# A per-channel bilinear shift built by a DRAM round trip with computed addresses instead of by matrix products

**Trace summary.** One profiled execution on the slowest core, in us unless ns is written; L12 is line 12 of the kernel. 1 busy time (PEld: TensorE's weight loads), 2 busy tenths in 40 slices (PEclk: granted clock), 3 DMA queues, 4 the chain that ended last, 5 costly groups with the idle time before them and its releaser, 6 DMA issues.

```text
span 692.7 us, 8622 instructions
## 1 busy us (share of the span) xinstructions
PE 623.1 (90%) x2812; PEld 276.1 (40%) x2812; DVE 537.4 (78%) x858; ACT 429.3 (62%) x737; POOL 384.5 (56%) x242
## 2 busy tenths in 40 slices
PE   3696888888779999999899999999999999986996
PEld 1232333322353332234334444444444444335982
DVE  6986899999943568888758788886978789685547
ACT  2478689989653453064465755757575655787772
POOL 2453777888612050219929689595959979430000
PEclk9898999999999999999979999999999999998999
DMA  8000000000006564404003040401204020200006
GB/s 326 11 0 0 1 0 0 0 0 0 0 6 155 128 170 112 92 0 92 0 16 77 1 92 0 91 2 27 66 0 92 1 30 1 31 1 0 1 1 243
DMA packets 28533, 32.36 MB, mean 47 GB/s; under 512 B 16976, under 2 KB 17104, under 8 KB 28368
## 3 DMA queue, kind: packets, MB, share of 16 engines
q1 hardware_dynamic: 27056, 27.33, 15.3%
q10 hardware_dynamic: 1440, 4.55, 2.7%
HBM read 5.83 MB, written 4.19 MB: 14 GB/s over the span
## 4 chain that ended last, share of the span: by engine, by line
PE 60%; DVE 19%; issue 8%; ACT 7%; POOL 4%; DMA 1%; DVEq 0%; POOLq 0%; ACTq 0%; SPq 0%
PE PS L1726 16%; PE PS L1713 10%; PE PS L1691 9%; PE PS L1599 6%; DVE RB L476 3%; PE PS L1680 3%; PE PS L1608 2%; PE PS L1746 2%; DVE RB L552 2%; DVE PS L544 2%; DVE RB L853 2%; DVE SM L692 1%; DVE RB L559 1%; PE PS L1853 1%; PE PS L1669 1%
## 5 line engine op out<-in xcount | busy, mean ns | idle before, releaser
L692 DVE TENSOR_REDUCE SM<-PS 128x1 f32<-128x512 f32 x256 | 164.6, 683 | 57.6 <-PE PS L1691 57.4
L1156 ACT ACTIVATE RB<-PS 128x512 f32<-128x512 f32 x256 | 138.8, 594 | 92.3 <-PE PS L1713 91.0
L1393 POOL TENSOR_TENSOR RB<-RB 128x1024 f32<-128x1024 f32 x60 | 141.5, 2378 | 7.1 <-DVE RB L721 4.8
L1713 PE MATMUL PS<-R 98*128 98x512 f32 x256 | 96.1, 454 | 1.3 <-ACT RB L1156 1.3
L1691 PE MATMUL PS<-R 96*128 96x512 f32 x256 | 87.4, 414 | 3.7 <-DVE SM L692 3.5
L1726 PE MATMUL PS<-RB 128*64 128x512 f32 x320 | 85.4, 616 | 0.0
L1713 PEld LDWEIGHTS PS<-R 98*128 98x128 f32 x256 | 39.0, 190 | 84.2 <-ACT RB L1156 53.9
L1526 PE MATMUL PS<-RA,W 128*128 (+1 forms) x128 | 63.1, 636 | 8.7 <-DVE RB L552 5.3
L1691 PEld LDWEIGHTS PS<-R 96*128 96x128 f32 x256 | 48.4, 191 | 34.8 <-DVE SM L692 19.7
L1393 POOL TENSOR_TENSOR EX<-EX,RB 128x1024 f32<-128x1024 f32 x24 | 56.5, 2372 | 0.8
L1726 PE MATMUL PS<-RB,RA 128*64 128x512 f32 x192 | 53.6, 637 | 0.0
(11 more groups left out here) (187 smaller groups left out, 1112.1 us busy)
## 6 DMA issues: line engine op xcount, KB each, us to landing
R<-WS SPq DMA_DIRECT2D x72, 128.0 KB, 2.4
X<-x SPq DMA_DIRECT2D x8, 512.0 KB, 8.1
RB<-RB SPq DMA_DIRECT2D x32, 128.0 KB, 3.9
RB<-RB ACTq DMA_DIRECT2D x14, 280.5 KB, 4.0
out<-X SPq DMA_DIRECT2D x7, 512.0 KB, 2.7
R<-R SPq DMA_DIRECT2D x20, 128.0 KB, 2.4
W<-pack SPq DMA_DIRECT2D x1, 1072.0 KB, 13.0
R<-R ACTq DMA_DIRECT2D x4, 128.0 KB, 3.3
```

Source lines behind the costliest of these rows:

```text
L692: v.tensor_reduce(MX[:, par, tile, h:h + 1], bank(2 + h), AX.X, ALU.max)\
L1156: act(slot[:, h * HALF:(h + 1) * HALF], bank(4 + h), ACT.Exp).then_inc(s["p_ready"], 1)
L1393: i = g.tensor_tensor(out, out, PT[j % SLOTS][par], ALU.add)
L1713: mm(bank(4 + h), stack(b, par, 1)[0:98, j * P:(j + 1) * P], stack(b, par, 0)[0:98, h * HALF:(h + 1) * HALF]).then_inc(s["t_mm"], 1)
```

**Timings so far.**

| | before |
|---|---|
| time, median of 3 | 692.61 us |
| profiled execution's own time | 694.53 us |
| its span | 692.7 us |
| PE busy | 623.1 us (90%) |
| DVE busy | 537.4 us (78%) |
| ACT busy | 429.3 us (62%) |
| POOL busy | 384.5 us (56%) |
| mean granted TensorE clock | 0.974 |

**Reference program.**

```python
x = x + _L0_conv_ref(_gn(x), ...)   # a selective-scan block
x = x + _L1_conv_ref(_gn(x), ...)   # a 3x3 convolution block
x = x + _L2_conv_ref(_gn(x), ...)   # attention over 1024 positions of each image
x = x + _L3_conv_ref(_gn(x), ...)   # the shift block:

def _L3_conv_ref(x, theta_s, w_dw, w_pw):
...
    xp = jnp.pad(x, ((0, 0), (0, 0), (1, 1), (1, 1)))
...
    t = -theta_s
    ft = jnp.floor(t)
    dt = t - ft
...
    y0 = jnp.clip(m[None, :] + ft[:, 0:1], 0, hp - 1)
    y1 = jnp.clip(m[None, :] + ft[:, 0:1] + 1, 0, hp - 1)
...
    z1 = xp[:, cidx, y0[:, :, None], x0[:, None, :]]
...
    s = z1 * (1 - dy) * (1 - dx) + z2 * (1 - dy) * dx + z3 * dy * (1 - dx) + z4 * dy * dx
    s = s * w_dw[None, :, None, None]
    return jnp.einsum('bchw,oc->bohw', s, w_pw)
```

**Patch.** The shift block is built anew. Each pair is normed and masked, written to a DRAM tensor whose planes have 33 columns and zeros between the planes, and read back by GpSimd's indirect DMA, whose start address per partition holds the channel's integer shift; two windows of 17 rows x 33 columns are read for each pair. The fraction is then applied: for pairs 0 to 3 in y by ScalarE and VectorE ahead of the store (function lerped) and in x by two pointwise taps on TensorE, for pairs 4 to 7 by four pointwise taps. Pairs 0 to 3 are prepared inside attention. In the attention of pairs 3 to 6 GpSimd waits for VectorE's masking pass before its own additions. In the last attention pair VectorE and GpSimd each add one of the two halves up to tile 5, and TensorE adds tiles 6 and 7 in the sum over partitions. TensorE runs matmuls on constants (`spin`) at some places in the first block and ahead of the last pointwise product. Helper functions of the old shift (transposed_out, back_out, hat_abs, distance, clear and others) are gone.

```diff
+ROW = WW + 1
+PLANE = 2 * HH * ROW
+GAP = HH * ROW
+HEAD = GAP + 64
+NPLANE = HEAD + P * PLANE + 64
+WINDOW = (HH // 2 + 1) * ROW
...
+        SCRATCH = [nc.dram_tensor("planes%d" % p, (NPLANE, 1), F32).ap() for p in range(PAIRS)]
...
-        CG = 16
-        ZEROED = (4, 8, 15, 16)
-        D = RB[:, 0:PAIRS * L].rearrange("p (c g) -> p c g", c=C)
...
+        IN_A, IN_B, IN_C, IN_D, GN1, BN1, GN2A, GN2B, GN3A, GN3B, GN3C, GN3D, GN3E = range(13)
...
+        NSTAGE = (HH + 1) * ROW
+        STAGE = RA.rearrange("p b n -> p (b n)")[:, 0:NSTAGE]
+        STAGE7 = WS.rearrange("p b n -> p (b n)")[:, 0:NSTAGE].bitcast(F32)
+        GM = RB[:, 15 * L:16 * L].rearrange("p (y x) -> p y x", y=HH)
...
+        WQ = W[:, OFF["bc0"]:OFF["bc0"] + 6 * C].rearrange("p (k c) -> p k c", k=6)
...
+        BATCHES = {GN3A: (0, 2), GN3B: (2, 4), GN3C: (4, 6), GN3D: (6, 7), GN3E: (7, 8)}
+        LERPED = 4
...
+            sp.wait_ge(s["zero_set"], 1)
+            for t in SCRATCH:
+                body = t[HEAD:HEAD + P * PLANE, :].rearrange("(p m) o -> p (m o)", p=P)
+                sp.dma_start(body[:, GAP:PLANE], ZERO[:, 0:GAP]).then_inc(s["gaps_zero"], 16)
...
+            def plane(p):
+
+                sp.wait_ge(s["plane_ready"], p + 1)
+                body = SCRATCH[p][HEAD - ROW:HEAD - ROW + P * PLANE, :].rearrange("(p m) o -> p (m o)", p=P)
+                sp.dma_start(body[:, 0:NSTAGE], staged(p)).then_inc(s["plane_last" if p in (5, 7) else "plane_out"], 16)
...
+            sp.wait_ge(s["gaps_zero"], 16 * 3 * PAIRS)
...
-            for g in range(2):
-                sp.wait_ge(s["am_zero"], ZEROED[g])
...
+            for p in range(3, PAIRS):
+                plane(p)
 
             for p in range(PAIRS - 1):
...
                 return i
...
+            def shifts():
+
+                v.wait_ge(s["theta_in"], 4 * 16)
+                link(v.tensor_scalar(TN, THETA, -1.0, 40.0, ALU.mult, ALU.min))
...
+                v.tensor_copy(COEF[:, 0:1], REST[:, 1:2])
...
             soft(0, 0)
             soft(0, 1)
...
+            v.wait_ge(s["root_done"], GN2B + 1 - GN1)
+            for q in range(3, PAIRS):
+                i = v.tensor_scalar(SH[:, q:q + 1], GS[:, q, 0:1], SC[:, q:q + 1], -1.0, ALU.mult, ALU.mult)
+            i.then_inc(s["coef_ready"], 1)
+            def masked(p):
+
+                v.wait_ge(s["coef_ready"], batch_of(p) + 1)
+                if p < LERPED:
+                    out, done = GM, "masked_in"
+                else:
+                    out, done = plane_of(staged(p))[:, 1:HH + 1, 0:WW], "plane_ready"
+                    v.wait_ge(s["pad_zero"], 2 if p in (5, 7) else 3)
+                    if p == 7:
+                        v.wait_ge(s["plane_last"], 16)
+                    elif p != 5:
+                        v.wait_ge(s["plane_out"], 64 if p == 4 else 80)
+                v.scalar_tensor_tensor(out, picture(p), GS[:, p, 0:1], SCM[:, p:p + 1, :].to_broadcast([P, HH, WW]),
...
+            def lerped(p):
+
+                v.wait_ge(s["masked_in"], p + 1)
+                v.wait_ge(s["lerp_done"], p + 1)
+                rows = plane_of(STAGE)[:, 1:HH, 0:WW]
+                v.tensor_scalar(plane_of(STAGE)[:, 0, 0:WW], GM[:, 0, :], FRAC[:, 0:1], None, ALU.mult)
+                v.scalar_tensor_tensor(rows, GM[:, 1:HH, :], FRAC[:, 0:1], rows, ALU.mult, ALU.add)\
+                    .then_inc(s["plane_ready"], 1)
+
+            side = {2: {15: lambda: means(0, 2)},
+                    3: {2: lambda: coefs_var(GN3A, 0, 2), 6: lambda: masked(0)},
+                    4: {3: lambda: lerped(0), 6: lambda: masked(1), 15: lambda: means(2, 4)},
+                    5: {2: lambda: coefs_var(GN3B, 2, 4), 3: lambda: lerped(1), 6: lambda: masked(2)},
+                    6: {3: lambda: lerped(2), 6: lambda: masked(3), 15: lambda: means(4, 6)}}
             for p in range(1, PAIRS - 1):
-                attend(p, p % 3)
-
-
-            def place(g, q):
-
-                v.wait_ge(s["am_zero"], ZEROED[g])
-                v.wait_ge(s["hat_abs"], 2 * g + 2)
-                r = slice(32 * q, 32 * q + 32)
-                for x, to in ((0, q), (WW // 2, q ^ 1)):
-                    at = 32 * to + x
-                    i = v.tensor_scalar(AM[g][1][r, :, at:at + WW // 2], HAT[1][g][r, :, x:x + WW // 2], -1.0, 0.0,
...
             def add(j):
 
                 v.wait_ge(s["p_ready"], 32 * (PAIRS - 1) + 2 * LAST[j] + 2)
-                for par in range(2):
-                    i = v.tensor_tensor(SA[1][par], SA[1][par], PT[j % SLOTS][par], ALU.add)
-                i.then_inc(s["add_dve"], 1)
+                v.tensor_tensor(SA[1][0], SA[1][0], PT[j % SLOTS][0], ALU.add).then_inc(s["add_dve"], 1)
...
+            def add3(p, h, b):
+
+                v.wait_ge(s["pw_mm"], 2 * p + h + 1)
+                v.tensor_tensor(half(X, p, h), bank(b + h), half(X, p, h), ALU.add).then_inc(s["res_done"], 1)
+
...
-            coefs_var(GN3A, 0, q)
+            lerped(3)
+            coefs_var(GN3C, 4, 6)
             for par in range(2):
...
             v.wait_ge(s["first_added"], 2 * PAIRS)
-            v.wait_ge(s["sum_mm"], 2 * PAIRS - 4)
-            for g in (2, 3):
-                distance(g, 0)
-                distance(g, 1)
+            add(2)
             for h in range(2):
                 scaled(q, h)
                 residual(q, h)
-            add(2)
-            coefs_shift(GN3A, 0, q)
+            add(3)
+            masked(4)
             end_stats(q, 0)
-            end_stats(q, 1)
-            add(3)
+            link(end_stats(q, 1))
+            one_stat(q)
+            masked(5)
             add(4)
-            for j in (5, 6, 7):
-                add(j)
+            coefs_var(GN3D, q, q + 1)
+            add(5)
+            masked(6)
             q = PAIRS - 1
             for h in range(2):
-                scaled(q, h)
-                residual(q, h)
+                v.wait_ge(s["pv_done"], 2 * CHUNKS * PAIRS - 1 + h)
+                v.wait_ge(s["rec_done"], 2 * q + h + 1)
+                link(v.tensor_tensor(bank(h), bank(h), OT[h], ALU.mult))
+                v.tensor_tensor(half(X, q, h), bank(h), half(X, q, h), ALU.add).then_inc(s["x2_done"], 1)
                 i = end_stats(q, h)
             link(i)
-            coefs_stat(q - 1, PAIRS)
-            coefs_var(GN3B, q - 1, PAIRS)
-            coefs_shift(GN3B, q - 1, PAIRS)
-            normed3(q - 1)
-
-
-            for n in range(9, 16, 2):
-                v.wait_ge(s["tr_mm"], n + 1)
-                transposed_out(v.tensor_copy, n).then_inc(s["tr_dve"], 1)
-            v.wait_ge(s["stack_in"], stacks_in(PAIRS))
-            for n in range(16):
-                v.wait_ge(s["s1_mm"], n + 1)
-                need(v, s["s2_mm"], n - 1)
-                v.tensor_copy(D1[n % 2], bank(n % 2)).then_inc(s["s1_copied"], 1)
-                if n in (1, 2, 3, 4, 7, 8, 9, 10):
-                    place(2 + n // 7, n - 1 if n < 7 else n - 7)
-
-            def add3(p):
-
-                v.wait_ge(s["pw_mm"], 2 * p + 2)
-                n = 4 + 2 * (p % 2)
+            one_stat(q)
+            add3(0, 0, 2)
+            coefs_var(GN3E, q, PAIRS)
+            add3(0, 1, 2)
+            masked(q)
+            for p, b in ((1, 4), (2, 2), (3, 4), (4, 2), (5, 0), (6, 4), (7, 6)):
                 for h in range(2):
-                    xs = half(X, p, h).rearrange("p (y k x) -> p y k x", k=2, x=WW // 2)
-                    new = PS[:, n:n + 2, h * HALF // 2:(h + 1) * HALF // 2].rearrange("p k (y x) -> p y k x", x=WW // 2)
-                    v.tensor_tensor(xs, new, xs, ALU.add).then_inc(s["res_done"], 1)
-
-            for n in range(1, 16, 2):
-                v.wait_ge(s["bk_mm"], n + 1)
-                back_out(v.tensor_copy, n).then_inc(s["bk_dve"], 1)
-                if n >= 9:
-                    add3((n - 9) // 2)
-            for p in range(4, PAIRS):
...
+            def weighted(k):
+
+                a.wait_ge(s["shift_done"], 1)
+                for par, of in enumerate((OF_A, OF_B)):
+                    own = W[of, OFF["wpw"] + par * C:OFF["wpw"] + (par + 1) * C]
+                    act(WQ[of, k, :], own, ACT.Identity, scale=COEF[of, k:k + 1]).then_inc(s["taps3_done"], 1)
...
+            def masks(nth):
+
+                lo, hi = BATCHES[nth]
+                root(nth, lo, hi)
+                a.wait_ge(s["root_done"], nth + 1 - GN1)
+                for p in range(lo, hi):
+                    i = act(SCM[:, p, :], MASK, ACT.Identity, scale=SC[:, p:p + 1])
+                i.then_inc(s["coef_ready"], 1)
+
+            def lerp(p):
+
+                a.wait_ge(s["pad_zero"], 1)
+                a.wait_ge(s["masked_in"], p + 1)
+                need(a, s["plane_out"], 16 * p)
+                act(plane_of(STAGE)[:, 1:HH + 1, 0:WW], GM, ACT.Identity, scale=REST[:, 0:1])\
+                    .then_inc(s["lerp_done"], 1)
...
```

(235 more changed lines are left out.)

244 lines of the change are left out of this document (92 added, 152 removed).

**Predicted.** After attention, TensorE's pointwise taps and the last pair's round trip were to bound the kernel. A 28 us gain there from 692.7 us, with plus 4 us in attention and 4 us back in the first block cancelling, gave 664 us, range 652 to 677.

**After the run.** Run time went down by 3.1%.

The changed kernel took 670.72 us (median of 4 runs, 666.89 to 673.29) against 692.59 us before: ratio 0.9689, 95% interval 0.9656 to 0.9721, so 3.1% faster. The forecast was 664 us.

The account below looks back on a forecast made before the run.

Parts of the forecast that it names:

- 28 us off behind attention's last pair: After attention: pairs 0 to 6 leave the chain, TensorE's taps and the last pair's round trip remain; gain 28 us.
- That end: From the sums' end near 628 us: taps, waits, last addition and store, ending the kernel at about 665 us.
- the 20 taps: After attention on TensorE: the 20 units not hidden, four quadrant products each at 1.15 us, take 23 us.
- the waits and filling around them: Around the taps: tail products, group statistics, banks and filling matmuls, about 9 us.
- The last pair's round trip: After attention: masking 1.3 us, store near 2.7 us and gather 5 us fit beside TensorE's work.
- The end of the sums: Last attention pair: split additions, six gathers issued first and three-tile sums end near 628 us, 6 us later.
- The first block: Clock 0.87 between 20 and 60 us: filling gives back some 4 us net of its matmuls and shift arithmetic.
- Attention: Inside attention: four maskings and lerps of 1.3 us each and the holding of GpSimd add 4 us.
- Making GpSimd wait for VectorE's masking before its own additions: Inside attention: this holding disturbs the order, counted with the maskings and lerps in plus 4 us.
- The way to the other side: GpSimd's gathers before its last additions: 16 at about 5 us each line up over 80 us, ending near 700 us.

**Why the forecast was right, and which of its terms were not.**

**The account as a whole.** The forecast took 28 us off behind attention's last pair and let 4 us lost in attention and 4 us gained in the first block cancel. Measured from the traces, the stretch behind the last pair's first sum is 34.8 us shorter (100.2 to 65.4 us; a "first sum" is VectorE's first addition of exponential tiles of a pair), attention ahead of it 6.5 us longer and the first block 4.3 us longer. The gain was thus 6.8 us larger than forecast and the rest 10.8 us worse. That the time came within 7 us of the forecast is in part luck: the two misses are of opposite sign.

**The main cause.** The kernel is faster because the shift behind attention takes 32 us instead of 67: from the end of the last sums over partitions to the last addition, 621.8 to 688.8 us before and 633.0 to 665.2 after. The old shift made transposes, two matrix products per channel and the copies between them for all pairs behind one another; the new one leaves 20 taps (products of one pair with one set of weights, each about 1 us) on TensorE behind the last pair's residual and statistics, and one round trip through DRAM that fits beside them. That TensorE bounds this end was shown by leaving out the 80 filling matmuls ahead of the last product: from the last pair's first sum to the last addition it took 56.5 us instead of 61.9, 5.5 us less, for 4.6 us of matmuls and 0.9 us of a clock that did not fall (1.00 against 0.83 from 640 to 650 us), and TensorE had no idle time ahead of its last product.

**That end, forecast.** The forecast put 37 us from the end of the sums over partitions to the end of the program; it took 35.7 (632.98 to 668.7). The mechanism was right and the total near, but two parts missed in opposite directions: the 20 taps took 19.3 us, not 23, since in a run of them one takes 0.98 or 0.90 us and not the 1.15 of a single one before; and the waits and filling around them took 12.1 us, not 9: 7.6 for the last pair's residual and statistics, and 4.6 for the filling matmuls, which could be had back. The last pair's round trip took 12.2 us where the forecast's parts make 9, and still fitted.

**The end of the sums: a term mis-sized.** The forecast put them 6 us later because of the split additions, the gathers that GpSimd issues first and the three tiles in the sum; from the last pair's first sum on, the stretch grew by 0.4 us. A pair has 14 additions of exponential tiles. Before, VectorE made all of the last pair's and ended them 27.4 us behind the first sum; after, VectorE made six and GpSimd four, TensorE took the last two tiles, and the last addition ended at 24.1 us; an indirect DMA (a transfer that GpSimd issues with an address for each partition) held GpSimd for only 1.0 to 1.7 us. That gave back what the longer sum cost: from the last addition to the end of the sums it took 1.9 us before and 5.7 after, with TensorE busy for 29.8 of the 30 us from 600 to 630. Yet the sums ended at 633 and not at 628, since what lies ahead of them had come 10.8 us later.

**The first block: the step that failed.** The forecast had it 4 us shorter, "filling raises it and gives back some 4 us net of its own matmuls and the shift arithmetic". The first attention sum came 4.3 us later. The filling (matmuls on constants that raise TensorE's granted clock, from 0.87 to 1.00 between 20 and 60 us) is worth about 2 us: without it the kernel took 672.79 us, and the first sum came 1.8 us later. But the shift arithmetic, VectorE's 20 small instructions that turn the shifts into addresses and weights, was on the path: with it moved from the first block to the start of the convolution the first sum came 7.6 us earlier and the kernel took 661.90 us. The forecast gave it no term of its own. Most of its instructions take 0.15 to 0.3 us, but it held VectorE for 7.1 us (63.5 to 70.6) because four of them took 1.1 to 1.2 us, each until a GpSimd instruction ended, and the product of GpSimd that VectorE's next large pass needs was there at 64.7. Of the 7.6 us, 6.2 are this hold; the other 1.4 go with TensorE, which sat idle for 7.5 us instead of 1.6 and then ran at a granted clock of 0.91 instead of 1.00 from 60 to 100 us.

**Attention: right in sign, mis-sized and made otherwise.** The forecast was 4 us longer. From the first sum of pair 0 to that of pair 1 it was 6.0 us shorter, and the six such steps behind it were 12.5 us longer, +6.5 together. The gain of 6.0 was not foreseen. Before, VectorE normed a picture for 2.93 us between two maxima, from 339.9 us; the windows around it in the kernel before show what followed (busy us of PE, PEld, DVE, ACT, POOL, then the granted clock, the DMA share and GB/s):

```profile
335.00:340.00 5.00, 5.00 (x28) 2.17 (x24) 3.47 (x9) 3.50 (x8) 4.84 (x4) 1.00 0.00 0
340.00:345.00 5.00, 3.01 (x16) 1.52 (x16) 4.71 (x5) 2.16 (x4) 5.00 (x2) 0.82 0.00 0
345.00:350.00 5.00, 5.00 (x16) 1.54 (x14) 1.87 (x3) 1.09 (x2) 1.21 (x2) 0.50 0.00 0
350.00:355.00 5.00, 5.00 (x16) 1.52 (x12) 1.05 (x2) 2.98 (x6) 0.00 (x0) 0.65 0.01 3
355.00:360.00 5.00, 5.00 (x22) 2.03 (x20) 4.79 (x8) 4.26 (x8) 0.54 (x1) 1.00 0.00 0
```

TensorE sat idle for 2.0 us, then the clock fell to half, 1.2 GHz, and the matmuls took twice as long for about 10 us. Most of the 6.0 us is this clock: in the trace without the filling ahead of the last product, a fall of the same length between 530 and 550 us (0.79 and 0.70) made a later step 4.7 us longer. The change gives that pass to ScalarE (1.24 us); TensorE was busy 9.5 of the 10 us from 340 to 350, the clock stayed at 1.00, and it did so in all seven traces of the changed kernel and its variants (40.93 to 40.98 us for this step), with and without filling in the first block. That the pass is the cause is argued from the traces; it was not put back alone.

The longer steps have two shown causes. To square the group norm's means, ScalarE waited 2.6 us for VectorE's statistics ahead of a copy that TensorE needed; with the squares behind that copy, at the start of the next pair, three steps fell by 1.4 us each and the kernel took 663.74 us. The forecast had no term for this wait. And the length of the masking and interpolation passes of pairs 0 to 3 is worth 3.2 us: with them cut to two rows or one the kernel took 664.09 us, part of which is a clock that did not fall. A fall of the clock in the changed kernel's trace is 1.6 us, and 3.4 us of the 12.5 stay open. Making GpSimd wait for VectorE's masking before its own additions, which the forecast counted among the costs, is worth nothing either way: without that wait the kernel took 670.62 us against 670.72.

**The way to the other side.** Gathers that take 5 us of GpSimd's time each were the danger named, with 700 us as the outcome; they took 1.0 to 1.7.

**What to carry to other kernels.**

Data movement that depends on a channel can be put into addresses of a DRAM round trip; its latency costs nothing as long as another engine has work for it, and then that engine's length is the price. An instruction slipped between others costs what the engine waits in it, not only its own length: look for the engine beside which it takes longer, and for a copy behind it that a busier engine needs. Give every piece of added work a term of its own, however small its instructions: here 20 of them cost 6 to 8 us. In one trace a stall of 2 us on TensorE came with a step 6 us longer, so judge every pass that is inserted by what TensorE does meanwhile.

**What the runs showed of the hardware.**

Some small instructions of VectorE took as long as GpSimd's beside them. The four long ones of the shift arithmetic ended at 64.71, 65.95, 67.30 and 68.65 us; the changed kernel's timeline of GpSimd at that place:

```profile
63.42 1.27 POOL L1382 TENSOR_TENSOR RB<-RB,RA 128x512 f32<-128x512 f32 x1
64.64 1.27 POOL L1379 TENSOR_TENSOR RB<-RB 128x512 f32<-128x512 f32 x1
66.00 1.28 POOL L1380 TENSOR_TENSOR RB<-RB 128x512 f32<-128x512 f32 x1
67.36 1.28 POOL L1382 TENSOR_TENSOR RB<-RB,RA 128x512 f32<-128x512 f32 x1
```

These end at 64.69, 65.91, 67.28 and 68.64. An instruction on 128 partitions x 2 elements thus took about seven times the 0.16 us of its neighbours; three of the four read a single tensor (two with constants, one a conversion from integers), the fourth two. A masking, which reads two tensors of SBUF and takes 1.28 us alone, took 2.29 beside a subtraction of GpSimd. The Trainium skill's "SBUF — State Buffer", section "Who interferes with whom", says that VectorE with two SBUF inputs, or in a two-port mode, and a GpSimd instruction that reads SBUF hold a shared port pair for a whole instruction, and that the one that issues second blocks. The trace agrees: 1.0 us was added to the masking of 1024 elements and to that of 64 alike (2.29 against 1.28, 1.29 against 0.28), which is a wait and not a lower rate.

The granted clock fell at places that differ between runs of one program. In attention it fell in a stretch in which TensorE was busy 8.8 of 10 us (440 to 450: 0.84 in the changed kernel's trace), and with the same busy time in the same stretch it did not in another run (8.82 with ScalarE's squares later, clock 1.00). Each fall there cost 1.4 to 4.7 us of a step. The Trainium skill's "TensorE: Matmul & The Clock Gate", section "Part 1: The HAM clock gate (the "warmup" mystery)", says that the clock is a gate opened by TensorE's activity and closed by its idleness. The fall at 340 us before, behind 2.0 us of idle time, agrees; which of the shorter gaps are followed by a fall stays open here.
